# A graph-network kernel: neighbour rows weighted on ScalarE and added on VectorE, search on unclamped half distances

## The edit

The search rows keep their sign and are not clamped: ScalarE copies PSUM out, VectorE searches it, GpSimd subtracts the row's own half square from the four values kept, and VectorE clamps a quarter of the rows at a time. In the first dense pass GpSimd only issues the gathers, straight from the stored places; ScalarE weights each gathered row block by an ACTIVATE with a scale per partition, VectorE does both adds, and TensorE joins the sums at sub-step 5 of the next chunk instead of at the end of the same one. The layer-norm stages behind it move to later sub-steps.

```diff
-                           ps[:, h * HB:(h + 1) * HB, :], ACT.Relu, bias=sq_col[:, bass.ds(QB * g + i, 1)],
-                           scale=-1.0).then_inc(gram_out, 1)
-                act.wait_ge(gram_out, 2 * QB * g + (2 * i + 2 + FREE))
-                act_fn(rows[:, par, HW:2 * HW], rows[:, par, HW:2 * HW], ACT.Copy, scale=-1.0).then_inc(row_second, 1)
+                           ps[:, h * HB:(h + 1) * HB, :], ACT.Copy).then_inc(gram_out, 1)
...
-                pool.wait_ge(gram_out, 2 * ib + (1 + FREE))
-                g.tensor_tensor(rows[:, par, 0:HW], rows[:, par, 0:HW], minus_one[:, :].to_broadcast([P, HW]),
-                                ALU.mult).then_inc(row_first, 1)
...
-                g.tensor_copy(near_val[:, bass.ds(ib, 1), :], top_val[:, par:par + 1, 0:NK])
+                g.tensor_tensor(near_val[:, bass.ds(ib, 1), :], top_val[:, par:par + 1, 0:NK],
+                                sq_col[:, bass.ds(ib, 1)].unsqueeze(2).to_broadcast([P, 1, NK]), ALU.subtract)
...
+            def quarter_clamp(g):
+                vals = near_val[:, bass.ds(g * QB, QB), :]
+                dve.wait_ge(near_kept, QB * g + (QB + FREE))
+                fixed(dve)
+                v.tensor_scalar_min(vals, vals, 0.0).then_inc(near_clamped, 1)
...
-            stages1 = {2: [linear2], 11: [turn_x1], 13: [linear3]}
-            a_pass(1, 0, by_quarter(scaled_lo, NC), stages1, None, add_neighbours)
+            stages1 = {5: [add_neighbours], 7: [linear2], 12: [turn_x1], 13: [linear3]}
+            a_pass(1, 0, by_quarter(scaled_lo, NC), stages1, None, joined_later=True)
...
+            def weigh(p, par, c):
+
+                for half in range(2):
+                    act.wait_ge(gathered[half], 16 * 2 * NK * p + 16 * 2 * NK)
+                    fixed(act)
+                    for r in range(2):
+                        for m in range(NK):
+                            last = act_fn(gath[:, half, r, m, :], gath[:, half, r, m, :], ACT.Copy,
+                                          scale=near_flat[:, bass.ds(c * (RB * NK) + (2 * half + r) * NK + m, 1)])
+                    last.then_inc(weighed, 1)
+
+            stages1 = {4: [weigh], 9: [take_acc1], 13: [deviation(0)], 14: [keep_x1], 15: [keep_x1_turned],
+                       16: [feat_high]}
...
+            def neighbour_sums(p, par, c):
+
+                dve.wait_ge(t_joined, p + (FREE - 1))
+                fixed(dve)
                 for half in range(2):
...
+                    both = gath[:, half, :, :, :]
+                    dve.wait_ge(weighed, 2 * p + (half + 1))
+                    v.tensor_tensor(pair_sums[:, half, :, :, :], both[:, :, 0:2, :], both[:, :, 2:4, :],
+                                    ALU.add).then_inc(half_added, 1)
+                    dve.wait_ge(half_added, 2 * p + (half + 1))
+                    v.tensor_tensor(t_rows[:, par, 2 * half:2 * half + 2, :], pair_sums[:, half, :, 0, :],
+                                    pair_sums[:, half, :, 1, :], ALU.add).then_inc(t_made, 1)
+
+            stages1 = normalise(0, residual1, x1_made, (11, 12, 13)) | {4: [neighbour_sums], 16: [feat_low]}
...
-            pool.wait_ge(scaled_lo, NC + 4)
+            pool.wait_ge(sq_stored, NC)
...
+            def gather_half(p, c, half):
+
+                if p:
+                    pool.wait_ge(half_added, 2 * p + (half - 1))
                 for r in range(2):
                     for m in range(NK):
                         g.indirect_dma_start(out=gath[:, half, r, m, :], out_offset=None, in_=scaled_rows,
-                                             in_offset=bass.IndirectOffsetOnAxis(ap=idx_now[:, half, r, m:m + 1], axis=0)
+                                             in_offset=bass.IndirectOffsetOnAxis(
+                                                 ap=near_idx[:, c * RB + 2 * half + r, m:m + 1], axis=0)
                                              ).then_inc(gathered[half], 16)
...
+            for p, c in enumerate(CHUNKS1):
+                for half in range(2):
+                    gather_half(p, c, half)
+                if p == 0:
+                    add_b2(3)
```

More of the change, by code:

```diff
@@ L90 @@
 ORDER = {1: (4, 1, 3), 2: (3, 1, 7), 3: (7, -1, 3)}
+CHUNKS1 = [ORDER[1][0]] + [c for i in range(NC // 2 - 1) for c in (i, i * ORDER[1][1] + ORDER[1][0] + ORDER[1][1])
+                          ] + [ORDER[1][2]]
 UNITS = {1: (0, 1, 2, 3), 2: (2, 3, 0, 1), 3: (0, 1, 2, 3)}
@@ L174, in build @@
         half = sb("half", [P, 1])
-        minus_one = sb("minus_one", [P, 1])
         pick = sb("pick", [96, P], BF16)
@@ L185, in build @@
         near_idx = sb("near_idx", [P, NB, NK], U32)
-        idx_now = sb("idx_now", [P, 2, 2, NK], U32)
         s_sum = sb("s_sum", [P, NB])
@@ L202, in build @@
         rest = work[0:96, 1, QW:QW + CW]
+        near_flat = near_val[:, :, :].rearrange("p b k -> p (b k)")
         gath = work[:, 0, :].rearrange("p (s r k d) -> p s r k d", s=2, r=2, k=NK)
@@ L245, in build @@
         gram_out = sem("gram_out")
-        row_first = sem("row_first")
-        row_second = sem("row_second")
+        near_clamped = sem("near_clamped")
         top_found = sem("top_found")
@@ L254, in build @@
         biased = sem("biased")
-        idx_copied = sem("idx_copied")
+        weighed = sem("weighed")
+        half_added = sem("half_added")
         gathered = [sem(f"gathered{i}") for i in range(2)]
-        pool_step = sem("pool_step")
         t_made = sem("t_made")
@@ L277, in build @@
         FREE = 2
-        SUM_AT = (12, 15)
         NORM = 3
@@ L415, in _, with a_pass @@
             pe.wait_ge(turned_out, SUBS * NC)
-            def a_pass(k, op, operand_ready, stages, first_stages=None, before_end=None):
+            def a_pass(k, op, operand_ready, stages, first_stages=None, joined_later=False):
                 def body(p, c, par, before, prev):
@@ L436, in body @@
                             last = mm(bank(par), op_hi[op][:, cols], low[:, s % RING, m * CW:(m + 1) * CW], start=False,
-                                      stop=s == SUBS - 1 and m == SB - 1 and before_end is None)
+                                      stop=s == SUBS - 1 and m == SB - 1 and not joined_later)
                         last.then_inc(sub_used, 1)
-                    if before_end is not None:
-                        before_end(p, par)
                 chunks(pe, body, k, stages, first_stages, last_of(k - 1))
@@ L527, in _, with add_neighbours @@
             pe.wait_ge(gram_out, 2 * NB + FREE)
-            def add_neighbours(p, par):
+            pe.sem_inc(t_joined, FREE)
+            def add_neighbours(p, par, c):
                 pe.wait_ge(t_made, 2 * p + 2)
@@ L702, in gram_row @@
                     act_fn(rows[:, par, h * HW:(h + 1) * HW].rearrange("p (m i) -> p m i", m=HB),
-                           ps[:, h * HB:(h + 1) * HB, :], ACT.Relu, bias=sq_col[:, bass.ds(QB * g + i, 1)],
-                           scale=-1.0).then_inc(gram_out, 1)
-                act.wait_ge(gram_out, 2 * QB * g + (2 * i + 2 + FREE))
-                act_fn(rows[:, par, HW:2 * HW], rows[:, par, HW:2 * HW], ACT.Copy, scale=-1.0).then_inc(row_second, 1)
+                           ps[:, h * HB:(h + 1) * HB, :], ACT.Copy).then_inc(gram_out, 1)
             def quarter_s(g):
                 vals = near_val[:, bass.ds(g * QB, QB), :]
-                act.wait_ge(near_kept, QB * g + (QB + FREE))
+                act.wait_ge(near_clamped, g + 1)
                 fixed(act)
@@ L739, in take_acc1 @@
             def take_acc1(p, par, c):
-                act.wait_ge(t_joined, p + 1)
+                act.wait_ge(t_joined, p + (1 + FREE))
                 act_fn(tmp_a[:, :], bank(par), ACT.Copy).then_inc(acc_taken, 1)
@@ L762, in feat_high @@
                 act_fn(op_hi[1][:, bass.ds(c * CW, CW)], ps[:, 4, :], ACT.Copy).then_inc(feat_hi, 1)
-            stages1 = {4: [take_acc1], 10: [deviation(0)], 12: [keep_x1], 15: [keep_x1_turned], 16: [feat_high]}
+            def weigh(p, par, c):
[9 more added lines that the diff above has]
+                       16: [feat_high]}
             last_quarter = {4: [lambda p, par, c: quarter_s(3), lambda p, par, c: quarter_root(3),
@@ L802, in _ @@
             v.memset(neg_half[:, :], -0.5)
-            v.memset(minus_one[:, :], -1.0)
             dve.wait_ge(ident_zero, 2)
@@ L850, in _, with a_pass @@
                                         ).then_inc(part_lo, 1)
-            def a_pass(k, stages, first_stages, own=None):
+            def a_pass(k, stages, first_stages):
                 def body(p, c, par, before, prev):
                     for s in range(SUBS + 1):
-                        if own is not None:
-                            own(s, p, par)
                         run_stage(before, s, prev, 1 - par)
@@ L916, in search @@
                 fixed(dve)
-                dve.wait_ge(row_first, QB * g + (i + 1))
-                fixed(dve)
-                dve.wait_ge(row_second, QB * g + (i + 1))
```

(27 more changed lines are left out.)

## What the kernel has to compute

```python
def _lap_mul(A, x):
    d = 1.0 / jnp.sqrt(jnp.sum(A, axis=-1))
    return d[:, None] * (A @ (d[:, None] * x))
# x is 4096 x 128, A = adj is 4096 x 4096, all float32
z = jax.nn.leaky_relu(_lap_mul(A, x) @ W1 + b1, negative_slope=0.1)
sq = jnp.sum(z * z, axis=-1)
d2 = jnp.maximum(sq[:, None] + sq[None, :] - 2.0 * (z @ z.T), 0.0)
S = jnp.exp(-jnp.sqrt(d2 + 1e-10) / 2.0)
S = the 4 largest of each row of S, the rest 0
x = _layernorm(x + _lap_mul(S + A, x) @ W2 + b2)
h = jax.nn.relu(A @ (x @ W3) + b3)
h = jax.nn.relu(A @ (h @ W4) + b4)
out = _layernorm(x + h)
```

## Baseline

| what | before |
|---|---|
| time, median of 3 runs | 1540.52 us (1529.66 to 1542.06) |
| profiled execution, its span | 1541.7 us |
| busy: PE, DVE, ACT, POOL | 1231.6, 1162.4, 935.9, 387.2 us |
| search, first and last MAX8 start | 529.97, 818.30 us |
| MAX8 on DVE, x32 | 141.2 us busy, 15.7 idle before |
| FIND_INDEX8 on DVE, x32 | 141.4 us busy, 0.3 idle before |
| first gather and last gather issued | 841.3, 1113.1 us |
| DVE pair adds waiting for POOL adds, 860 to 1100 us | 74.4 us in 8 waits |
| PE, DVE, ACT, POOL busy in 1000 to 1040 us | 33.14, 28.20, 21.98, 32.94 us |
| the same in 1160 to 1240 us (second dense pass) | 80.00, 69.58, 62.45, 0.00 us |

### Profiler output for the unedited kernel

One profiled execution on the slowest core, in us unless ns is written; L12 is line 12 of the kernel. 1 busy time (PEld: TensorE's weight loads), 2 busy tenths in 40 slices (PEclk: granted clock), 3 DMA queues, 4 the chain that ended last, 5 costly groups with the idle time before them and its releaser, 6 DMA issues.

```text
span 1541.7 us, 16634 instructions
## 1 busy us (share of the span) xinstructions
PE 1231.6 (80%) x5630; PEld 950.9 (62%) x5630; DVE 1162.4 (75%) x1073; ACT 935.9 (61%) x929; POOL 387.2 (25%) x350
## 2 busy tenths in 40 slices
PE   2666786768999888898985458787799999997796
PEld 2555665557787555454543346666678888886675
DVE  3455676667888399999999347777698888897686
ACT  1455566657777467666666235555567777775573
POOL 0000000000000245554553878888710000000000
PEclk9887798899999899999997778999899999998898
DMA  8999998898875000000005547676649999697791
GB/s 321 422 410 395 363 343 346 337 348 306 317 286 232 1 0 0 14 0 14 0 14 219 211 156 276 269 278 266 245 177 369 376 366 368 266 359 288 292 359 50
DMA packets 56384, 372.23 MB, mean 241 GB/s; under 512 B 5904, under 2 KB 14864, under 8 KB 34320
## 3 DMA queue, kind: packets, MB, share of 16 engines
q1 hardware_dynamic: 34640, 291.91, 49.5%
q10 hardware_dynamic: 17600, 71.31, 11.3%
q0 software_dynamic: 4096, 8.40, 1.6%
HBM read 300.29 MB, written 71.30 MB: 241 GB/s over the span
## 4 chain that ended last, share of the span: by engine, by line
PE 23%; DVE 13%; POOL 12%; issue 10%; ACT 5%; DMA 3%; POOLq 0%; DVEq 0%; ACTq 0%
POOL work L1119 9%; PE ps L436 7%; PE ps L431 6%; PE ps L432 6%; DVE top_idx L924 5%; DVE top_val L921 5%; DMA out_x<-tmp_c 3%; ACT stream L702 3%; POOL work L1127 2%; DVE low L860 2%; ACT stream L706 2%; PE ps L521 1%; PE ps L522 1%; PE ps L524 1%; PE ps L523 1%
## 5 line engine op out<-in xcount | busy, mean ns | idle before, releaser
L860 DVE TENSOR_TENSOR low<-stream,high 128x1024 fp32r<-128x1024 f32 x384 | 470.4, 1258 | 83.9 <-ACT high L648 42.0
L648 ACT ACTIVATE high<-stream 128x1024 fp32r<-128x1024 f32 x384 | 400.5, 1057 | 186.5 <-PE ps L436 174.5
L436 PE MATMUL ps<-low,op_hi 128*128 128x512 f32 x768 | 248.6, 406 | 94.8 <-DVE low L860 94.5
L431 PE MATMUL ps<-high,op_hi 128*128 128x512 f32 x768 | 310.5, 404 | 5.5 <-ACT high L648 5.1
L432 PE MATMUL ps<-high,op_lo 128*128 128x512 f32 x768 | 304.8, 397 | 0.0
L436 PEld LDWEIGHTS ps<-low,op_hi 128*128 128x128 f32 x768 | 146.1, 194 | 138.4 <-DVE low L860 109.7
L406 PE MATMUL ps<-ident,stream 128*128 128x128 f32 x1024 | 156.6, 312 | 71.3 <-ACT work L623 49.5
L623 ACT ACTIVATE work<-ps 128x1024 f32<-128x1024 f32 x128 | 130.4, 1019 | 131.4 <-DMA adjT<-work 115.2
L406 PEld LDWEIGHTS ps<-ident,stream 128*128 128x128 f32 x1024 | 141.9, 163 | 88.9 <-ACT work L623 56.1
L521 PE MATMUL ps<-op_hi,high 128*128 128x512 f32 x256 | 154.3, 603 | 41.9 <-ACT stream L702 38.0
L702 ACT ACTIVATE stream<-ps,sq_col 128x2048 f32<-128x2048 f32 x64 | 123.2, 1967 | 103.6 <-DVE top_idx L924 81.2
(11 more groups left out here) (112 smaller groups left out, 1504.5 us busy)
## 6 DMA issues: line engine op xcount, KB each, us to landing
stream<-adjT SPq DMA_DIRECT2D x104, 2048.0 KB, 7.5
stream<-in_adj SPq DMA_DIRECT2D x32, 2048.0 KB, 13.4
adjT<-work ACTq DMA_DIRECT2D x64, 1024.0 KB, 8.0
stream<-adjT SPq DMA_DIRECT2D x4, 1024.0 KB
scaled_rows<-work ACTq DMA_DIRECT2D x4, 512.0 KB, 3.2
work<-scaled_rows,idx_now POOLq DMA_INDIRECT x128
out_x<-tmp_c ACTq DMA_DIRECT2D x8, 256.0 KB, 3.6
w_sb<-in_L_gnn_W SPq DMA_DIRECT2D x4, 64.0 KB, 3.8
```

Source lines behind the costliest of these rows:

```text
L431: mm(bank(par), op_hi[op][:, cols], a_hi, start=s == 0 and m == 0, stop=False)
L436: last = mm(bank(par), op_hi[op][:, cols], low[:, s % RING, m * CW:(m + 1) * CW], start=False, stop=s == SUBS - 1 and m == SB - 1 and befo ...
L648: act_fn(high[:, s % RING, :], stream[:, UNITS[k][s // SPU], (s % SPU) * SW:(s % SPU + 1) * SW], ACT.Copy).then_inc(high_made, 1)
L860: v.tensor_tensor(low[:, s % RING, :], stream[:, UNITS[k][s // SPU], (s % SPU) * SW:(s % SPU + 1) * SW], high_f[:, s % RING, :], ALU.subtr ...
```

## A guess before measuring

GpSimd's gathers plus arithmetic were taken to bound the first dense pass; 44 us from seven chunks, about 7 first chunk, 2 search, up to 3 earlier gathers, less a few for norm stages: about 52 us less, 1488 us, range 1468 to 1512.

## On the chip

Change in run time: -3.4%.

| what | before | after |
|---|---|---|
| time, median | 1541.29 us (4 runs, 1529.66 to 1546.21) | 1489.65 us (4 runs, 1478.19 to 1499.37) |
| ratio to before, 95% interval | 1 | 0.9663 (0.9601 to 0.9726) |
| span of the profiled execution | 1541.7 us | 1476.0 us |
| first MAX8 starts | 529.97 us | 526.40 us |
| first gather starts | 841.3 us | 833.9 us |

The kernel became 3.4% faster, about 52 us by the medians. The profiled execution of after is the fastest of its four, so the difference of the two spans (65.7 us) is more than the change is worth: what lies behind the last join took 405.8 us before and 386.7 us after. About 9 us of that is the join's new place, five sub-steps into the next chunk.

The account below looks back on a forecast made before the run.

Parts of the forecast that it names:

- The mechanism: First dense pass: GpSimd's chain repeats every 36.15 us per chunk; taking its arithmetic off leaves 29 to 30 us.
- The size of the term: First dense pass: seven chunks give back about 6.3 us each, 44 us.
- the loop that remains: First dense pass after the change: 25.1 us of gather issues plus landing, weighting and adding of one half, near 29 us.
- its 6.2 us of weighting: First dense pass, ScalarE: weighting gathered rows takes at most 16 x 0.39 = 6.2 us per chunk.
- its 2.2 us of adding: First dense pass, VectorE: the sums of gathered rows take about 2.2 us per chunk.
- its slower path: First dense pass: gathers, landing, weighting, adding and norm stages in series, near 38 us per chunk, 1555 us; slower given 0.02.
- The sums of VectorE and ScalarE: First dense pass, work per chunk as next limits: VectorE near 27 us, ScalarE near 26 us.
- The 11 us to be taken off GpSimd: First dense pass: two multiplies and two adds with their waits, about 11 us per chunk, leave GpSimd.
- 7 us for the first chunk's join: First dense pass: the first chunk no longer ends with its own join, about 7 us gained.
- counted 2 us: Search: VectorE's two scans set the pace, the removed negation is off the path, 2 us gained.

## Review

### Why the prediction was right

It gave 1488 us, range 1468 to 1512, with about 52 us gained; measured were 1489.65 us and 52 us. The mechanism held: GpSimd's arithmetic limited the first dense pass. That the sum came out so exactly is in part luck, since the terms missed in opposite directions.

- **The main cause: GpSimd's arithmetic stood in line with its gathers in the first dense pass.** The prediction said so. With that arithmetic cut to 4 of 128 columns and nothing else changed, the kernel took 1500.15 us instead of 1543.5, and each steady chunk (from the second join of neighbour sums to the seventh) lost 4.9 us for 5.2 us taken off GpSimd.
- **The size of the term is luck in its parts.** The prediction put the gain there at 6.3 us for each of seven chunks, 44 us, and the eight joins, where TensorE adds a chunk's neighbour sums to its accumulator, took 260.8 us from the first to the last before and 217.6 after, 43.2 us less. But from the second join to the eighth only 24.1 us were gained, 4.0 per chunk. The other 19.1 us came between the first join and the second: that interval was 48.2 us long before, not 36.15, and is 29.1 now. The prediction had read one steady chunk and multiplied it by seven. Before, GpSimd issued 24 gathers, and not 16, between the first chunk's arithmetic and the last of the second chunk's, since the arithmetic on the second half of a chunk stood in its queue behind the gathers of the next chunk's first half. After, nothing stands between the gathers, and those of the second chunk were all issued by 887 us. With the arithmetic cut but its place in the queue kept, the interval was still 43.2 us. That the order is what costs there is argued from the queue and not tested alone.
- **What was mis-sized: the loop that remains.** The prediction made it 25.1 us of gather issues plus landing, weighting and adding of one half, near 29, and took 29 to 30 us per chunk. Its own terms do not give that: half of its 6.2 us of weighting and of its 2.2 us of adding make 29.3 us with a landing of nothing, and 31.3 with the 2 us that it used for landing in its slower path. Measured were 31.1 us over seven chunks. They are 26.5 us of gather issues and gaps, as a gather cost 1357 instead of 1291 ns, and 34.4 us of waiting for VectorE's add in all, 4.9 per chunk. From the issue of a chunk's last gather to usable rows it took 5.30 to 6.78 us in the three longest landings on the chain of waits.
- **The sums of VectorE and ScalarE were not too low, but they are not floors.** Predicted were near 27 and near 26 us per chunk. Busy were VectorE for 24.7 and ScalarE for 23.1 us. With half of the gathers left out, when ScalarE no longer waited for rows, a chunk still took 29.1 us, since the stages of three engines wait for each other.
- **The 11 us to be taken off GpSimd were too many.** In the five steady chunks before, multiplies and adds were 7.2 us of busy time per chunk, and the index copies with the gap of 0.8 us behind each another 3.1. The gathers with their own gaps were 25.8, not 25.1.
- **The join's place is a side effect.** Moved alone together with the stages behind it, the arithmetic left on GpSimd, it brought 1533.49 us against 1543.5, with chunks still 35.8 us apart. The prediction had 7 us for the first chunk's join; the 8 us by the ratio fit.
- **The search hardly matters.** The prediction said that VectorE's two scans bound it and counted 2 us. The scans took 282.6 us before and after, the first one started 3.6 us earlier (0.8 us of that was there when the search began), and the search part alone took 1537.96 us against 1543.5, ratio 0.9932 to 1.0003. The three parts measured alone add up to 0.33 + 0.52 + 2.72 = 3.6%, against 3.4% for the whole.
- **The path to a slower kernel came about in part.** The fear was that gather, landing, weighting and adding would stand in series, near 38 us per chunk. GpSimd did stand idle for an add in five places, for 10.07, 12.47, 2.42, 4.74 and 4.72 us, and one chunk took 36.0 us between joins; the others took 28.6 to 32.5 us. There are two buffers, one for each half of a chunk, so the gathers of one half can run while the other is weighted. Weighting itself was free: with 14 of its 16 instructions gone from each chunk the time was 1488.67 us.
- **Contention is not the main cause.** VectorE's lows were 14.4 us shorter in total after the change (470.4 against 456.0 us). But in the five steady chunks before, VectorE's lows are 0.7% of the chain of waits, GpSimd's instructions 69% and issue 29%: VectorE was waiting for GpSimd, and its stretched lows were mostly hidden. With the join moved alone the lows fell to 461.0 us in all, but the stretch had only moved to the norm stage (24.3 instead of 8.9 us), so that run does not part the two. A share of contention may lie in GpSimd's own arithmetic: one and the same add took from 1.26 to 2.17 us before, in the steady chunks 1.67 in the mean, which is 0.8 us per chunk above its shortest. What stretched it was not measured apart.

The Trainium skill, page "SBUF — State Buffer", section "Who interferes with whom", says that a VectorE instruction with two SBUF inputs contends with a GpSimd instruction that reads SBUF. By that rule the arithmetic moved away should free the lows, and the trace agrees: 1.36 us a low in 925 to 1060 us before, and 1.22 after.

### What to carry to other kernels

When an engine both issues indirect gathers and computes on what they bring, count issue and arithmetic as one queue: while that queue has no wait in it, arithmetic taken out of it comes back almost one for one (4.9 us for 5.2 here), until the loop of gather, landing, weighting and adding is the longest. Then cheaper arithmetic does not help: here seven eighths of the weighting were worth nothing and half of the gathers 2% of the time. Whether more buffers would help was not tested. Before sizing the next limit, look for the landing time of the transfer inside the loop, and do not take the busiest engine's sum as the floor where stages of three engines wait for each other. And before multiplying one steady chunk's gain by the number of chunks, read every interval: here the first one held 19.1 of 43.2 us.

### What the runs showed of the hardware

Each gather of 128 rows cost GpSimd 0.94 us and a gap of 0.30 us while VectorE was quiet in the stretch shown here, and often 1.96 to 1.97 us beside VectorE's back-to-back lows. The timeline of GpSimd and the timeline of VectorE, both after:

```profile
839.75 1.97 POOL L1120 DMA_INDIRECT work<-scaled_rows,near_idx  x1 [0.30 <-issue]
...
926.87 0.94 POOL L1120 DMA_INDIRECT work<-scaled_rows,near_idx  x1 [0.30 <-issue]
928.11 0.94 POOL L1120 DMA_INDIRECT work<-scaled_rows,near_idx  x1 [0.30 <-issue]
```

```profile
835.14 17.98 DVE L864 TENSOR_TENSOR low<-stream,high 128x1024 fp32r<-128x1024 f32 x15
...
933.16 0.69 DVE L1022 TENSOR_TENSOR work<-work 128x512 f32<-128x512 f32 x1 [8.21 <-ACT work L766]
```

The slow gather falls into the fifteen lows, the fast ones into the 8.21 us in which VectorE waited. It is not a rule without exception: at 848.83 us, still among those lows, a gather took 1.03 us. The gathers were dearer in the denser pass, 1291 ns in the mean before and 1357 after; whether VectorE's work is the cause stays open.

A small GpSimd operation is not cheap in proportion. With 4 of 128 columns a multiply took 459 ns where the full one took 1910 in the kernel before, a quarter of the time for a thirty-second of the data.

The other direction of contention shows in the kernel before. The timelines of VectorE and of GpSimd:

```profile
1042.18 3.22 DVE L860 TENSOR_TENSOR low<-stream,high 128x1024 fp32r<-128x1024 f32 x1
```

```profile
1042.40 1.91 POOL L1127 TENSOR_TENSOR work<-work,near_val 128x1024 f32<-128x1024 f32 x1
1044.47 2.08 POOL L1133 TENSOR_TENSOR work<-work 128x512 f32<-128x512 f32 x1 [0.16 <-POOL work L1127]
```

A low of usually 1.22 us took 3.22 while the multiply of 1.91 us ran. The norm stage's scale-and-shift was stretched in the same way once the moved join had brought it beside that arithmetic. VectorE and GpSimd in that kernel:

```profile
936.84 4.42 DVE L983 TENSOR_SCALAR tmp_b<-tmp_b,moments,rstd 128x128 f32<-128x128 f32 x4
```

```profile
937.54 1.91 POOL L1121 TENSOR_TENSOR work<-work,near_val 128x1024 f32<-128x1024 f32 x1
939.62 1.31 POOL L1127 TENSOR_TENSOR work<-work 128x512 f32<-128x512 f32 x1 [0.16 <-POOL work L1121]
```

One chunk later, with no arithmetic beside them, the same four took 1.12 us.
